# Gated two-layer Flamingo block on eight cores: bias stripes issued together, ternary weights' passes in two pieces, a guard column, expert square sums on ScalarE, 16 filler products, new orders

### What is the reference?

```python
x = x + tanh(g_xattn[0]) * attention0(layernorm(x), ctx)     # 16 heads of 16, 77 keys, fp32
x = x + tanh(g_ffn[0])   * ffn0(layernorm(x))
x = x + tanh(g_xattn[1]) * attention1(layernorm(x), ctx)     # scores / SCALE instead of * SCALE
x = x + tanh(g_ffn[1])   * experts1(layernorm(x))

# ffn0: two layers with ternary weights and activations rounded to 127 levels
def bitlinear(x, w, b):
    xq = act_quant(x * rsqrt(mean(x * x) + 1e-5))            # 127 / max|x|
    wq = weight_quant(w)                                     # clip(round(w / mean|w|), -1, 1) * mean|w|
    return xq @ wq.T + b
ffn0 = bitlinear(gelu(bitlinear(x, w1, b1)), w2, b2)         # w1 1024 x 256, w2 256 x 1024

# experts1: the best of 8 experts of 256 x 256, weighted by its probability
probs = softmax(x @ router_w.T + router_b)
y = x @ expert_w[argmax(probs)] + expert_b[argmax(probs)]
return y * max(probs)
```

### Which lines change?

- The bias of the first ternary layer is added to both halves of a tile one after the other; before, they were two steps that the order kept apart.
- The weights' passes (absolute sum, rounding, sign) go in two pieces of 1024 columns for each matrix instead of four of 512.
- Attention output and its weights get one more column that holds a constant, so that a square sum over 257 columns already has the epsilon in it. A small step on GpSimd (`ff_variance`) goes; the bias factor (`over`) is one column, broadcast as it is read.
- In the expert part the variance comes from a square sum of the centred rows on ScalarE, not from statistics on VectorE.
- Of 46 fillers 16 stay, most in other places.
- The orders of TensorE, ScalarE, VectorE and GpSimd are new nearly everywhere. Among others the scores of the second tile come before the weighing of the first, the values and keys of layer 1 come later, and some of the expert products come earlier.

```diff
@@ -38,7 +38,11 @@
 FIRST_HEAD = [min(P * c // KEYS, H - VH) for c in range(PC)]
 EPS = 1e-5
 MAGIC = 12582912.0
+GUARD_SCALE = ((1.0 + EPS) / D) ** 0.5
+GUARD = EPS / GUARD_SCALE
 WSCALE = 1024.0
+EXPERT_SCALE = WSCALE / D ** 0.5
+EXPERT_GUARD = (EPS * D) ** 0.5
...
-        self.centred = sb(n + "centred", [P, D + 2])
-        self.mean_var = sb(n + "mean_var", [P, 2]) if layer else self.centred[:, D:D + 2]
+        self.centred = sb(n + "centred", [P, D + 3])
+        self.mean_var = sb(n + "mean_var", [P, 2]) if layer else self.centred[:, D + 1:D + 3]
...
-        self.x_out = sb(n + "x_out", [P, D + 1])
+        self.x_out = sb(n + "x_out", [P, D + 2])
...
         self.xsq = sb(n + "xsq", [P, 1])
-        self.var_eps = sb(n + "var_eps", [P, 1])
         self.norm = sb(n + "norm", [P, 1])
         self.std = sb(n + "std", [P, 1])
-        self.over = sb(n + "over", [P, 2 * STRIPE])
+        self.over = sb(n + "over", [P, 1])
...
         self.t, self.banks, self.spare = t, banks, spare
-        self.stats = sb(n + "stats", [P, 6])
-        self.mean_var = sb(n + "mean_var", [P, 2])
-        self.var_eps = sb(n + "var_eps", [P, 1])
+        self.squares = sb(n + "squares", [P, D + 1])
+        self.xsq = sb(n + "xsq", [P, 1])
         self.rstd = sb(n + "rstd", [P, 1])
         self.gated = sb(n + "gated", [P, 1])
...
-        abs_sum = sb("abs_sum", [P, 2, 4])
+        abs_sum = sb("abs_sum", [P, 2, 2])
...
-        wo_centred = [sb(f"wo_centred{i}", [P, C, D + 1]) for i in range(2)]
+        wo_centred = [sb(f"wo_centred{i}", [P, C, D + 2]) for i in range(2)]
...
             def attn_out(a):
+                pe.wait_ge(s_v_ones, 10)
                 pe.wait_ge(s_wo_centred[a.layer], C + 2)
                 pe.wait_ge(a.s_headsT, a.nth(1))
                 for c in range(C):
-                    mm = pe.matmul(a.bank(1)[:, 0:D + 1], a.headsT[:, c, :], wo_centred[a.layer][:, c, :],
+                    mm = pe.matmul(a.bank(1)[:, 0:D + 2], a.headsT[:, c, :], wo_centred[a.layer][:, c, :],
                                    start=(c == 0), stop=(c == C - 1))
                 mm.then_inc(a.s_out_psum, 1)
...
             def weight_sum(n, dst):
 
+                pe.wait_ge(A0[0].s_probsT_low, 3)
                 pe.wait_ge(s_fixed, 4)
                 pe.wait_ge(s_abs[n], PIECES)
                 pe.matmul(dst, ones[:, :], abs_sum[:, n, :], start=True, stop=True).then_inc(s_abs_psum[n], 1)
@@ -532,7 +536,7 @@
 
                 pe.wait_ge(f.s_xqT, 1)
                 pe.wait_ge(f.s_scale, 4)
-                pe.matmul(f.banks[0][0:2 * STRIPE, D:D + P], f.over[:, :], ident, start=True, stop=True).then_inc(f.s_xmT_psum, 1)
+                pe.matmul(f.banks[0][0:2 * STRIPE, D:D + P], f.over[:, :].to_broadcast([P, 2 * STRIPE]), ident, start=True, stop=True).then_inc(f.s_xmT_psum, 1)
...
-            def hidden_bias(f, half):
+            def hidden_bias(f):
 
                 pe.wait_ge(f.s_xqT, 2)
                 pe.wait_ge(s_small, SMALL)
-                row = slice(half * STRIPE, half * STRIPE + 1)
-                pe.matmul(f.banks[1 + half][:, :], f.over_row[row, :], b1_rows[row, :], start=False, stop=True,
-                          tile_position=(half * STRIPE, 0)).then_inc(f.s_h_psum, 1)
+                for half in range(2):
+                    row = slice(half * STRIPE, half * STRIPE + 1)
+                    pe.matmul(f.banks[1 + half][:, :], f.over_row[row, :], b1_rows[row, :], start=False, stop=True,
+                              tile_position=(half * STRIPE, 0)).then_inc(f.s_h_psum, 1)
...
             pe.wait_ge(s_fixed, 1)
-            keep_warm(11, banks[1][1])
+            keep_warm(3, banks[1][1])
             query_turn(A0[0])
+            keep_warm(1, banks[1][1])
             keys(0, [banks[1][2 + o][:, 0:KEYS] for o in range(C)])
             query(A0[0])
             scores(A0[0])
             values(0, banks[1][3])
+            keep_warm(1, banks[1][1])
             query_turn(A0[1])
             max_turn(A0[0])
             subtract_max(A0[0], 0)
             subtract_max(A0[0], 1)
             value_rows(0, 0, banks[1][2])
+            keep_warm(1, banks[1][1])
             value_rows(0, 1, banks[1][3])
             probs_turn(A0[0], 0)
             probs_turn(A0[0], 1)
             probs_turn(A0[0], 2)
-            keep_warm(1, banks[1][1])
-            keep_warm(1, banks[1][1])
             query(A0[1])
+            scores(A0[1])
             weigh_high(A0[0], 0)
+            pe.wait_ge(A0[0].s_probsT_low, 2)
+            keep_warm(1, banks[0][1])
             weigh_high(A0[0], 1)
             weigh_low(A0[0], 0)
+            weight_sum(0, banks[0][2][:, D:D + PIECES])
             weigh_high(A0[0], 2)
             weigh_low(A0[0], 1)
+            keep_warm(1, banks[0][1])
             weigh_low(A0[0], 2)
-            scores(A0[1])
+            max_turn(A0[1])
             heads_turn(A0[0])
-            keep_warm(5, banks[0][1])
-            max_turn(A0[1])
-            attn_out(A0[0])
+            weight_sum(1, banks[0][3][:, D:D + PIECES])
             subtract_max(A0[1], 0)
             subtract_max(A0[1], 1)
-            weight_sum(0, banks[0][2][:, D:D + PIECES])
-            keep_warm(1, banks[0][0])
-            weight_sum(1, banks[0][3][:, D:D + PIECES])
+            attn_out(A0[0])
             probs_turn(A0[1], 0)
             probs_turn(A0[1], 1)
             probs_turn(A0[1], 2)
-            ff_turn(FF[0])
-            keys(1, [banks[0][3][:, o * KEYS:(o + 1) * KEYS] for o in range(C)])
             weigh_high(A0[1], 0)
             weigh_high(A0[1], 1)
+            keep_warm(1, banks[0][0])
             weigh_low(A0[1], 0)
             weigh_high(A0[1], 2)
             weigh_low(A0[1], 1)
             weigh_low(A0[1], 2)
-            keep_warm(2, banks[1][1])
+            keep_warm(3, banks[1][1])
+            heads_turn(A0[1])
+            ff_turn(FF[0])
+            attn_out(A0[1])
             over_turn(FF[0])
-            keep_warm(2, banks[1][1])
-            heads_turn(A0[1])
-            query_means(banks[1][3][:, D:2 * D])
-            attn_out(A0[1])
             hidden(FF[0], 1)
             hidden(FF[0], 0)
-            hidden_bias(FF[0], 0)
-            keep_warm(5, banks[1][0])
+            hidden_bias(FF[0])
             ff_turn(FF[1])
-            keep_warm(2, banks[1][1])
-            hidden_bias(FF[0], 1)
+            query_means(banks[1][3][:, D:2 * D])
+            keys(1, [banks[0][3][:, o * KEYS:(o + 1) * KEYS] for o in range(C)])
             values(1, banks[1][3][:, 0:D])
             over_turn(FF[1])
+            hidden(FF[1], 0)
             hidden(FF[1], 1)
-            hidden(FF[1], 0)
-            hidden_bias(FF[1], 0)
-            hidden_bias(FF[1], 1)
-            keep_warm(9, banks[0][1])
+            hidden_bias(FF[1])
+            value_rows(1, 0, banks[0][3])
+            value_rows(1, 1, banks[1][3])
+            keep_warm(2, banks[0][1])
+            pe.wait_ge(FF[1].s_gel, 1)
+            keep_warm(1, banks[1][1])
             hidden_turn(FF[0], 0)
             hidden_turn(FF[0], 1)
-            pe.wait_ge(FF[1].s_gel, 1)
-            keep_warm(4, banks[1][1])
+            keep_warm(1, banks[1][1])
             ff_out(FF[0], 0)
             ff_out(FF[0], 1)
             hidden_turn(FF[1], 0)
             hidden_turn(FF[1], 1)
             query_turn(A1[0])
-            value_rows(1, 0, banks[0][3])
-            value_rows(1, 1, banks[1][3])
             ff_out(FF[1], 0)
             query(A1[0])
             ff_out(FF[1], 1)
             scores(A1[0])
             query_turn(A1[1])
-            keep_warm(2, banks[1][1])
             query(A1[1])
             max_turn(A1[0])
-            keep_warm(1, banks[1][0])
             subtract_max(A1[0], 0)
             subtract_max(A1[0], 1)
             scores(A1[1])
             probs_turn(A1[0], 0)
             probs_turn(A1[0], 1)
             probs_turn(A1[0], 2)
+            weigh_high(A1[0], 0)
             max_turn(A1[1])
-            weigh_high(A1[0], 0)
             weigh_high(A1[0], 1)
+            weigh_low(A1[0], 0)
             subtract_max(A1[1], 0)
             subtract_max(A1[1], 1)
-            weigh_low(A1[0], 0)
             weigh_high(A1[0], 2)
             weigh_low(A1[0], 1)
             weigh_low(A1[0], 2)
             probs_turn(A1[1], 0)
+            heads_turn(A1[0])
             probs_turn(A1[1], 1)
-            heads_turn(A1[0])
             probs_turn(A1[1], 2)
+            attn_out(A1[0])
             weigh_high(A1[1], 0)
             weigh_high(A1[1], 1)
+            expert_turn(EX[0])
             weigh_low(A1[1], 0)
-            attn_out(A1[0])
             weigh_high(A1[1], 2)
             weigh_low(A1[1], 1)
             weigh_low(A1[1], 2)
-            expert_turn(EX[0])
+            expert_pair(EX[0], 1, 0)
+            expert_pair(EX[0], 1, 1)
+            router(EX[0])
             heads_turn(A1[1])
             expert_pair(EX[0], 0, 0)
```

(270 more changed lines are left out.)

30 lines of the change are left out of this document (11 added, 19 removed).

### Where does the old version spend its time?

One profiled execution on the slowest core, in us unless ns is written; L12 is line 12 of the kernel. 1 busy time (PEld: TensorE's weight loads), 2 busy tenths in 40 slices (PEclk: granted clock), 3 DMA queues, 4 the chain that ended last, 5 costly groups with the idle time before them and its releaser, 6 DMA issues.

```text
span 78.3 us, 1678 instructions; the slowest of 8 cores (76.4 to 78.3 us)
## 1 busy us (share of the span) xinstructions
PE 70.8 (90%) x568; PEld 43.3 (55%) x568; DVE 51.7 (66%) x159; ACT 47.2 (60%) x113; POOL 34.0 (43%) x60
## 2 busy tenths in 40 slices
PE   5995777999999999999999999998989799999950
PEld 2354544759457948234436697665677365434730
DVE  1042586661928854824957998888857959999970
ACT  4211335965978988895879999658789545210000
POOL 0020356000000899596020065999999987700000
PEclk9999999758999999999999999999999999999999
DMA  0989999539999500000000000000000000000022
GB/s 7 238 194 300 295 322 322 156 119 336 355 331 339 205 17 0 4 0 0 0 0 0 0 0 8 0 0 4 0 0 8 0 0 0 0 0 4 0 72 70
DMA packets 2765, 7.26 MB, mean 93 GB/s; under 512 B 826, under 2 KB 1602, under 8 KB 2116
## 3 DMA queue, kind: packets, MB, share of 16 engines
q1 hardware_dynamic: 2612, 7.05, 29.2%
q10 hardware_dynamic: 144, 0.09, 0.4%
HBM read 6.88 MB, written 0.26 MB: 91 GB/s over the span
## 4 chain that ended last, share of the span: by engine, by line
PE 71%; DVE 10%; DMA 7%; ACT 4%; issue 3%; SPq 1%; DVEq 0%; ACTq 0%
PE bank L627 12%; PE bank L482 8%; DMA wq_sb<-wq 7%; PE bank L441 6%; PE bank L517 5%; PE bank L606 5%; PE bank L549 4%; PE bank L620 4%; PE bank L487 3%; PE bank L411 3%; PE bank L472 3%; PE bank L556 2%; PE bank L563 2%; PE bank L541 2%; PE bank L456 2%
## 5 line engine op out<-in xcount | busy, mean ns | idle before, releaser
L627 PE MATMUL bank<-warm 128*64 128x512 bf16 x46 | 14.3, 439 | 0.9 <-DVE plus_half L1078 0.9
L1539 POOL TENSOR_SCALAR w_r<-w,w_inv 128x512 f32<-128x512 f32 x8 | 5.4, 693 | 12.0 <-DVE w_inv L1129 12.0
L1531 POOL TENSOR_TENSOR ew_low<-ew,ew_high 128x512 f16<-128x512 f32 x8 | 9.2, 1156 | 0.1
L627 PEld LDWEIGHTS bank<-warm 128*64 128x64 bf16 x46 | 4.9, 123 | 7.4 <-issue 4.7
L1089 DVE TENSOR_TENSOR a0t_probsT<-bank,a0t_probsT 128x512 f16<-128x512 f32 (+1 forms) x12 | 6.7, 597 | 1.9 <-ACT a0t_probsT L779 1.9
L1525 POOL TENSOR_SCALAR ew<-ew 128x512 f32<-128x512 f32 x8 | 4.9, 617 | 5.1 <-ACT ew_high L779 4.6
L482 PE MATMUL bank<-first,a0t_probs 128*128 128x128 f32 x40 | 6.5, 295 | 0.7 <-ACT a0t_probs L799 0.5
L1316 DVE SCALAR_TENSOR_TENSOR e_acc<-bank,e_mix_w,e_acc 128x256 f32<-128x256 f32 x14 | 6.3, 478 | 0.5
L779 ACT ACTIVATE a0t_probsT<-bank 128x512 f16<-128x512 f32 (+1 forms) x12 | 6.2, 523 | 0.6 <-PE bank L482 0.2
L832 ACT ACTIVATE w_t<-w_r,minus_magic 128x512 bf16<-128x512 f32 x8 | 5.5, 723 | 0.7 <-POOL w_r L1539 0.7
L482 PEld LDWEIGHTS bank<-first,a0t_probs 128*128 128x128 f32 x40 | 4.7, 150 | 1.8 <-issue 1.7
(11 more groups left out here) (193 smaller groups left out, 162.5 us busy)
## 6 DMA issues: line engine op xcount, KB each, us to landing
w<-w SPq DMA_DIRECT2D x2, 1024.0 KB, 10.4
ew<-experts SPq DMA_DIRECT2D x2, 1024.0 KB, 16.8
layer_sb<-layer SPq DMA_DIRECT2D x1, 1024.0 KB, 15.7
first<-pack_a SPq DMA_DIRECT2D x1, 333.0 KB, 4.3
x_in<-x SPq DMA_DIRECT2D x2, 128.0 KB, 4.3
wq_sb<-wq SPq DMA_DIRECT2D x1, 256.0 KB, 5.8
wv_sb<-wv SPq DMA_DIRECT2D x1, 256.0 KB, 5.5
wo_sb<-wo SPq DMA_DIRECT2D x1, 256.0 KB, 6.2
```

The source lines that it names most:

```text
L627: pe.matmul(bank[0:64, :], warm[:, :], warm[:, :].unsqueeze(1).to_broadcast([P, HALF // 64, 64]), start=True, stop=True)
L1531: G.tensor_tensor(ew_low[:, c, 2 * g:2 * g + 2, :].rearrange("p e n -> p (e n)"), ew[:, c, 2 * g:2 * g + 2, :].rearrange("p e n -> p (e n) ...
L1539: G.tensor_scalar(piece(w12_r, n, i), piece(w12, n, i), w_inv[:, n:n + 1], MAGIC, ALU.mult, ALU.add).then_inc(s_round[n], 1)
```

### What were the times without the change?

| | |
|---|---|
| median of 3 runs | 80.45 us (79.91 to 80.86) |
| the profiled execution: time, span of its slowest core | 80.13 us, 78.3 us |
| spans of the eight cores | 76.4 to 78.3 us |
| TensorE busy | 70.8 us (90%), 568 products, 14.3 us of it in 46 fillers |
| VectorE, ScalarE, GpSimd busy | 51.7 us (66%), 47.2 us (60%), 34.0 us (43%) |
| chain of waits, by engine | TensorE 71%, VectorE 10%, DMA 7%, ScalarE 4% |

### Faster or slower?

The kernel now needs 2.3% more time.

The kernel after takes 81.94 us (median of 4 runs, 81.68 to 82.28) beside 80.38 us for the kernel before. The ratio is 1.023, with a 95% interval of 1.015 to 1.031: slower by more than the noise, where 77.9 us was forecast. Medians take all runs; a ratio with its interval leaves out executions in a slower state that any kernel here can fall into, in which some cores show a lower granted clock.

What follows compares the result with a forecast made beforehand. Between 20 and 44 us the chain of waits was taken to run almost wholly through TensorE, much of it filler. 80.45 - 3.5 - 0.6 + 1.5 = 77.85 us; predicted 77.9 us, between 75.6 and 80.9 us.

Steps and rivals of the forecast that it cites:

- the fillers at the start: Start: eleven fillers ran 4.24 us, yet the granted clock fell to 0.65 and 0.50 between 14 and 18 us.
- the price of the clock: Start: with three fillers the first keys, queries and scores meet a slow engine, an estimated cost of 1.5 us.
- the three steps that were counted: Start, TensorE: first keys, queries and scores, the real work for which the 1.5 us was put.
- The gain: Savings expected: 3.5 us in the middle and 0.6 us in the expert part.
- fillers and waits in the middle: Between 20 and 44 us on TensorE: 3.5 us of 5.44 us in filler groups saved, the rest returning as wait.
- the part with the experts: Expert part: square sums on ScalarE take two statistics of about 0.4 us each from VectorE's queue, 0.6 us saved.
- the four groups of 5, 5, 9 and 4: Chain's filler groups between 20 and 44 us: 1.20, 1.20, 2.06 and 0.98 us, about one filler each kept.
- both bias stripes issued together: Second gelu begins about 1 us earlier, counted within the 3.5 us, not beside it.
- The way to the other side: Middle: 30 fillers fewer lose TensorE's clock, saving shrinks to 1 us, clock costs 3 us, 81.85 us; slower by over 1%: 0.13.

Runs made afterwards that it cites:

- the start put right: Kernel after with the three constants ahead of the first tile's statistics and 11 first fillers instead of 3: 76.75 us, then 76.37 us beside 80.05 us for the kernel before.

### Why was the prediction wrong?

**The main cause, in short.** The change cut the fillers at the start from 11 to 3 and put the constant that they read behind a step that waits for x. TensorE then ran its first real work, up to 12 us in the fastest core and 23 us in the slowest, at about half its rate (2.00 us for eight query products that take 1.06 us at full rate). With the 11 fillers and the constants put back in front, the changed kernel took 76.37 us beside 80.05 us for the kernel before, instead of 81.94 us beside 80.38 us. The same start alone in the kernel before cost 4.45 us (84.53 beside 80.08 us, ratio 1.056, 1.034 to 1.078).

**The step that failed is the price of the clock.** The prediction saw that three fillers would let the first keys, queries and scores meet a slow engine, and put 1.5 us for it. The whole start measured 4.45 us in the kernel before and some 5.6 us in the kernel after (81.94 to 76.37 us). Already the three steps that were counted grew by 2.3 us in length: keys from 1.12 to 1.99 us, queries from 1.16 to 2.00 us, scores from 0.81 to 1.41 us. And more steps ran slowly, all of them ahead of the first tile's heads. In the slowest core against the same groups at full rate: values 1.99 against 1.09 us, subtraction of the maximum 1.20 against 0.69 us, ten transposes 2.38 against 1.38 us, second query 1.91 against 1.06 us, 3.3 us in all. Not all of this is loss: with quick keys TensorE waits some 0.5 to 0.8 us for the query weights behind them. That the fillers took 0.39 us each at the start and 0.24 us later had been read rightly as a slow start. How long it would last without the fillers could not be read from the kernel before, and the prediction gave no reason for ending it with the scores.

**It drew the wrong lesson from the fillers at the start.** It noted that they ran for 4.24 us and that the granted clock fell again at 14 us all the same, and so priced their loss low. In fact they stand in the wait for x and for the query weights, so they cost nothing on the way to the end: in the changed kernel with the constants first, the first transpose starts at 5.03 us behind 11 fillers and at 5.17 us behind three. And they took the slow time upon themselves. Two runs separate number and start. Three fillers from 0.94 us on, with 2.75 us of idle time behind them, brought 81.56 us. Eleven fillers from 4.5 us on, which hold back the first transpose by 3.8 us, brought 78.40 us. So the eleven fillers count for more than when TensorE starts. What in them counts stays open. It is not the lack of gaps alone: in the kernel after, TensorE was busy for 6.38 of the 6.39 us from 4.12 us on, with three fillers, one more and real products, and stayed slow, while 4.88 us of fillers alone were followed by quick products.

The Trainium skill, "TensorE: Matmul & The Clock Gate", section "What's actually happening", says that "the default state is throttled, and activity releases the throttle". By that rule, the traces agree in part: the first products of every variant are slow, and 11 fillers end it. But without them TensorE stayed slow through 6.4 us of activity without a gap, and in two cores until 23 us. The same section of the Trainium skill puts the penalty of the ramp, for modelling, at under 1% of a typical kernel's span. Here the measurement decides: 3 fillers instead of 11, with the constants first in both, cost 6% (81.56 beside 76.75 us).

**The move of one line was overlooked.** The constants had moved behind the first statistics in VectorE's order. Statistics that wait for x until 3.6 us then hold a filler that needs nothing from memory. This made TensorE start at 4.12 us. By itself it is the smaller part: 0.4 us with three fillers, and with 11 fillers 1.65 us by the medians, or some 3 us between cores whose granted clock stayed up.

**The gain was about right as a sum, less so in its parts.** The prediction counted 3.5 us for fillers and waits in the middle and 0.6 us for the part with the experts, 4.1 us. With the start put right it was 3.7 us. The fillers alone gave 1.3 us: with only the four groups of 5, 5, 9 and 4 in the middle cut to one each and all orders as before, 78.76 beside 80.05 us. The rest was not taken apart, so that the sum came near is in part luck. One piece held: with both bias stripes issued together, the second gelu of the first tile starts 0.85 us behind the first, not 1.83 us. The part with the experts gave nothing: from the first attention output of layer 1 to the end of the last addition 16.5 us before and 17.0 us after, with either start, though VectorE no longer computes the statistics. There the new order puts two pairs of expert products ahead of the second tile's attention output, whose start came 3.5 us behind the first tile's before and 4.9 us after; that this is what ate the gain was not tried by itself.

**The way to the other side had its time right by luck and its place wrong.** As its strongest rival the prediction named a clock lost in the middle of the kernel, for want of 30 fillers, for 81.85 us. In the slowest core of the kernel after, the granted clock is 1.00 in every stretch and the products in the middle are quick; the whole loss lies ahead of 27 us, where this core is 7.1 us behind the kernel before.

### What carries over to other kernels?

Price a filler by what it covers. At a start that waits for a load it was free, and it took the slow rate upon itself; in the middle, 19 fillers that made up most of 5.4 us of the chain were worth 1.3 us, as other engines' steps took their place. When fillers at the start are cut, look up how long equal groups of real products take at either rate and add up all that come before the change-over, not only the first; here it came anywhere between 12 and 23 us, and the slowest core counts. And see that what the fillers read is written ahead of any step that waits for memory.

### What did the runs show of the hardware that was not expected?

- The granted clock column shows 1.00 from the start, also where eight products take 2.00 us instead of 1.06 us. In these traces it did not tell slow from quick before its first fall; equal groups of products have to be compared by length.
- When TensorE becomes quick differs widely between cores with the same program in one execution: about 12 us in one core, 23 us in two others, with spans of 75.4 against 80.1 and 79.9 us. With 11 fillers, even started late, the eight cores end within 0.5 us of each other (76.1 to 76.6 us) in the profiled execution and within 0.9 to 1.3 us in the three others. Three fillers thus cost by their spread as well, since the slowest of eight counts.
- Also after a quick start the granted clock fell in single cores in the midst of work: to 0.50 between 22 and 24 us in the slowest core of one run with the start put right, after TensorE had been busy for 1.94 and 1.58 us of the two stretches of 2 us before. Its span was 74.9 us against 72.8 to 73.6 us of cores at full clock.
